# The latent product moved from step 2 to step 4 of each eight, with a second buffer set for one head

### What is the reference?

```python
x = L0_attn_x
xn = _layernorm(x, axis=-1)
s = _L0_attn_ref(xn, ...)
g = _silu(_L0_ffn_ref(xn, ...))
return x + s * g

# inside _L0_attn_ref
q = _rms_norm(x @ wq_a.T, q_norm_w) @ wq_b.T
...
kv_up = _rms_norm(kv_c, kv_norm_w) @ wkv_b.T
...
scores = (jnp.einsum('bshd,bthd->bhst', q_nope, k_nope) + jnp.einsum('bshd,btd->bhst', q_pe, k_pe)) * scale
scores = jnp.where(causal[None, None], scores, jnp.finfo(scores.dtype).min)
probs = jax.nn.softmax(scores, axis=-1)
out = jnp.einsum('bhst,bthd->bshd', probs, v).reshape(b, s, NH * V_DIM)
return out @ wo.T
```

### Which lines change?

The product of a chunk with the latents is issued at step 4 of the next eight instead of step 2. The second head's transposed probabilities get a second set of buffers, so both heads alternate between two sets, and their transposes wait for the product two chunks before. Fillers stand on other steps: "A" at 8 of 16 instead of 12, the output projections at 30, 2, 5, 6, 10, 13, 16, 18 instead of 29, 30, 1, 5, 6, 9, 13, 14, some of the first iteration's too; the drain has seven projections instead of six, three of them ahead of the last chunk's product.

```diff
-    if s % 16 == 12 and pair + 2 < NP:
+    if s % 16 == 8 and pair + 2 < NP:
         out.append(("A", pair + 2))
...
-    if s in (4, 6) and it == 0:
-        out.append(("HT", s // 2 - 2))
+    if s in (4, 5) and it == 0:
+        out.append(("HT", s - 4))
...
-    if s in OUT_STEPS and (it or s >= SPI - 4):
-        out.append(("out", NT * (it if s >= SPI - 4 else it - 1) + OUT_STEPS.index(s)))
+    if s in OUT_STEPS and (it or s >= SPI - 2):
+        out.append(("out", NT * (it if s >= SPI - 2 else it - 1) + OUT_STEPS.index(s)))
...
-FFN_STEPS = [8, 9, 12, 13, 14, 16, 17, 20]
-OUT_STEPS = [29, 30, 1, 5, 6, 9, 13, 14]
+FFN_STEPS = [8, 10, 12, 13, 14, 16, 18, 20]
+OUT_STEPS = [30, 2, 5, 6, 10, 13, 16, 18]
 M_STEPS = [21, 22]
-PV_STEP = 2
+PV_STEP = 4
...
-DRAIN = [("out", NT * (NI - 1) + t) for t in range(2, NT)]
+DRAIN = [("out", NT * (NI - 1) + t) for t in range(1, NT)]
...
-            return PT[ob % 2 if h == 0 else 2]
+            return PT[2 * h + ob % 2]
...
+        PT.append([sb(f"probsT3_{j}", [P, BLOCKS[j], P], f16) for j in range(2)])
...
-                free = ob - 1 if h == 0 else ob
+                free = ob - 1
...
             for j, (kind, i) in enumerate(DRAIN):
-                if j == 2:
+                if j == 3:
                     times_latents(0, NO - 1)
                 fill[kind](0, i)
...
-                if u % 4 == 3 and u // 4 + 1 < NP:
-                    pool.wait_ge(s_wr, W(it, (u + 1) // 4 + 1, GP))
+                if u % 4 == 2 and u // 4 + 1 < NP:
+                    pool.wait_ge(s_wr, W(it, u // 4 + 2, GP))
...
                 drain(0, item)
-                if j == 1:
+                if j == 2:
                     low_latent_out(0, NO - 1)
                 apply_gate(j)
...
-            apply_gate(NT - 2)
             apply_gate(NT - 1)
```

### What did one profiled run look like?

How to read it: one execution, slowest core, us unless ns; L and a number is a source line. 1 busy time by engine, 2 the same in 40 slices (tenths; PEclk the granted TensorE clock), 3 DMA queues, 4 the chain that set the end, 5 groups by cost and what they waited for, 6 DMA issues and landing times. The chain is left out here.

```text
span 573.5 us, 11057 instructions
## 1 busy us (share of the span) xinstructions
PE 476.6 (83%) x3088; PEld 373.9 (65%) x3088; DVE 434.5 (76%) x1350; ACT 390.3 (68%) x1049; POOL 370.0 (65%) x316
## 2 busy tenths in 40 slices
PE   4888789989887988898979988898889988997661
PEld 3766567767674767586747775777567756775540
DVE  6987776498776777778777877687777778886677
ACT  3533475477777767786878778677877778777540
POOL 0646645467676667677777776667767677776057
PEclk9999999999998999999999999899999999998797
DMA  7540064466848675787568665866587758755463
GB/s 288 176 116 1 14 143 96 103 123 138 152 97 174 141 155 97 149 185 142 110 137 192 134 117 120 179 129 123 122 176 152 136 110 155 148 111 102 78 194 146
DMA packets 197681, 76.90 MB, mean 134 GB/s; under 512 B 172816, under 2 KB 189840, under 8 KB 197520
## 3 DMA queue, kind: packets, MB, share of 16 engines
q1 hardware_dynamic: 197216, 75.54, 61.3%
q10 hardware_dynamic: 432, 1.00, 0.4%
HBM read 24.60 MB, written 2.10 MB: 47 GB/s over the span
## 5 line engine op out<-in xcount | busy, mean ns | idle before, releaser
L1062 DVE SCALAR_TENSOR_TENSOR probsHL<-bank,rinv,probsHL 128x128 f16<-128x128 f32 (+3 forms) x256 | 139.9, 546 | 49.3 <-ACT probsHL L685 44.7
L685 ACT ACTIVATE probsHL<-bank,rinv 128x128 f16<-128x128 f32 (+3 forms) x256 | 134.7, 527 | 52.3 <-DVE rinv L1070 40.1
L1054 DVE CUSTOM_DVE_ANT_0 bank<-bank,mask 128x128 f32<-128x128 f32 (+3 forms) x256 | 126.2, 493 | 46.1 <-PE bank L505 45.7
L818 POOL TENSOR_TENSOR ql<-q,qh 128x512 fp32r<-128x512 f32 x64 | 81.8, 1279 | 113.8 <-ACT qh L668 113.8
L674 ACT ACTIVATE bank<-bank,nmax 128x128 f32<-128x128 f32 (+3 forms) x256 | 127.9, 500 | 12.4 <-DVE nmax L1054 12.3
L505 PE MATMUL bank<-kTh,qh 128*128 128x128 f32 (+3 forms) x256 | 96.5, 377 | 26.4 <-DVE probsHL L1062 23.1
L792 POOL TENSOR_TENSOR q<-q,CQ 64x512 f32<-64x512 f32 x60 | 77.3, 1288 | 26.8 <-DMA qs<-q 22.1
L505 PEld LDWEIGHTS bank<-kTh,qh 128*128 128x128 f32 x256 | 48.9, 191 | 69.8 <-DVE probsHL L1062 49.4
L525 PE MATMUL bank<-probsT,ch 128*64 128x256 f16 (+1 forms) x768 | 64.4, 271 | 31.9 <-DMA probsT<-probsHL 31.9
L505 PE MATMUL bank<-kTl,qh 128*128 128x128 f32 (+3 forms) x256 | 83.6, 327 | 0.0
L505 PE MATMUL bank<-kTh,ql 128*128 128x128 f32 (+3 forms) x256 | 83.1, 325 | 0.0
(11 more groups left out here) (122 smaller groups left out, 877.2 us busy)
## 6 DMA issues: line engine op xcount, KB each, us to landing
Wbuf<-in_wp SPq DMA_DIRECT2D x64, 144.0 KB, 3.0
qs<-q SPq DMA_DIRECT2D x120, 64.0 KB, 2.2
Wbuf<-in_wp SPq DMA_DIRECT2D x64, 112.0 KB, 2.7
xin<-in_x SPq DMA_DIRECT2D x8, 256.0 KB, 5.1
probsT<-probsHL SPq DMA_TRANSPOSE x128, 4.0
Wbuf<-in_x SPq DMA_DIRECT2D x1, 2048.0 KB, 10.2
out<-acc SPq DMA_DIRECT2D x8, 256.0 KB, 2.0
Wbuf<-in_wb SPq DMA_DIRECT2D x1, 1024.0 KB, 8.8
```

Source lines behind the costliest of these rows:

```text
L685: act.activation(PN[n // 2 % 4][:, f:f + w], sBank[n % 4][:, 0:w], ACT.Identity, scale=rinv[:, n // 2 % 4, n % 2:n % 2 + 1]).then_inc(s_ph, 1)
L818: pool.tensor_tensor(ql[u % 4][:, :], q32[u % AHEAD][:, :], qh[u % 4][:, :].bitcast(f32), ALU.subtract)\
L1054: dve.tensor_tensor_reduce(sBank[n % 4][:, 0:w], sBank[n % 4][:, 0:w], mask[:, S - w:S], 1.0, -MASKED, ALU.add, ALU.min, nmax[:, n % 8:n % ...
L1062: dve.scalar_tensor_tensor(out=dst[:, f + w:f + 2 * w], in0=sBank[n % 4][:, 0:w], scalar=rinv[:, n // 2 % 4, n % 2:n % 2 + 1], in1=dst[:, ...
```

### How fast was the old version?

| | before |
|---|---|
| time, median of 3 | 580.3 us (576.37 to 580.32) |
| profiled execution | 575.31 us, span 573.5 us |
| PE busy | 476.6 us (83%) |
| DVE busy | 434.5 us (76%) |
| ACT busy | 390.3 us (68%) |
| POOL busy | 370.0 us (65%) |
| mean granted TensorE clock | 0.972 |

### Faster or slower?

The kernel now needs 0.8% less time.

| | before | after |
|---|---|---|
| time, median | 580.3 us | 575.3 us |
| ratio (95% interval) | | 0.992 (0.989 to 0.995) |
| profiled execution | 575.31 us, span 573.5 us | 578.07 us, span 576.3 us |
| PE busy | 476.6 us | 485.6 us |
| mean granted TensorE clock | 0.972 | 0.956 |

The change made the kernel 5 us faster, 0.8%, where some 14 us were forecast. The two profiled executions do not show it: the one of before was among its quickest, at a granted clock of 0.972, while the other executions of before whose clock is known had 0.946 to 0.969.

What follows compares the result with a forecast made beforehand. TensorE was taken to set the pace, dense but for waits for transposes and score banks. Of 31.9 us won back, 13 us went to banks and 5 us to projections, leaving about 14: 580.3 to about 566 us, range 553 to 579.

Steps and rivals of the forecast that it cites:

- some 14 us: Whole kernel: gain left from the 31.9 us transpose wait after 13 us for banks and 5 us for projections.
- The wait for the transposes should vanish.: TensorE before the latent product: wait for the last transposed probabilities, 31.9 us in 32 chunks, forecast to go entirely.
- the two steps won: Transposes before the latent product: two steps of about 1.8 us, some 3.6 us, against a wait never above 1.9 us.
- Fillers only move.: TensorE's steps: no product added or removed; one output projection goes from the steps into the drain, about neutral.
- The bank wait: TensorE waiting for a free score bank: grows from about 0.55 to 0.95 us a chunk, 13 us over 32 chunks.
- The strongest way to the other side: Bank wait takes back all 31.9 us, projections at step 30 wait 1.3 us and more; near 590 us; slower by over 1%: 0.10.
- The output projection at step 30: First projection after the product at step 28: half its wait for high copy and low part exposed, 5 us in eight iterations.

### Why was the prediction wrong?

**The main cause.** The kernel gained 5 us instead of some 14 because SyncE, which issues the transfers, stands waiting in front of a chunk's last two transposes of probabilities and of a rotary swap (the transfer that a query's rotation needs), and filler A, moved from step 12 to step 8 of 16, put this stand there. A is the product that absorbs the key weights into the query weights. The load of the next query weights is issued three steps after A and waits until GpSimd has split the old ones, 3.4 us a time; in the trace SyncE issues nothing meanwhile (284.9 to 288.3 us), so everything behind the load is late. With those loads issued six steps later and nothing else touched, the changed kernel took 545.1 us instead of 575.3, and TensorE's waits for transposes and for the merged weights were gone. The same sort of edit, four steps later, brought the kernel before from 580 to 566.2 us. So the stand cost 13 us before and 30 us after, and without it the change is worth 21 us; these are differences of four measured times, and the 4 to 5 us of the whole change are what is left of the 21 when the stand costs 17 more.

| time, us | loads three steps after A | loads later |
|---|---|---|
| product at step 2, A at 12 (before) | 580 | 566 |
| product at step 2, A at 8 | 624 | 560 to 571 |
| the change, but A at 12 | 582 | 577 |
| the change, A at 8 (after) | 575 | 545 |

**"The wait for the transposes should vanish."** This was the step that failed. It set the two steps won, 3.6 us, against TensorE's longest wait of 1.9 us for transposed probabilities, as if the transposes would go on landing when they had landed. With the product at step 4 and A left at step 12, none of that wait was left among TensorE's waits; with A at step 8, 7.5 of 25.3 us stayed between 150 and 500 us, in pieces of up to 1.8 us, and 9.4 of 31.9 us over the whole span. A's move alone, with the product still at step 2, made single waits of up to 5.7 us and 624 us in all. The two steps were spent on the stand.

**"Fillers only move."** The second half of the same step. The forecast gave A's place no price. It had two. At step 12, once the product's wait is gone, TensorE comes to the next pair's first query too early for GpSimd's split of the rotary weights and waits 11.9 us for it between 150 and 500 us (1.0 before). At step 8 this wait is gone, but the stand is in the wrong place, and through a late swap, GpSimd's rotation, ScalarE's fixed order and VectorE it comes out as 10.0 us of TensorE's waiting for the merged weights, where it was 4.7. Each link of that chain was read in the timeline and not cut by itself; the later loads cut it at its head, and all of it went.

**The bank wait.** TensorE's wait for a free score bank was forecast to grow from 0.55 to about 0.95 us a chunk, 13 us over the span. In the changed kernel it grew from 23.1 to 30.8 us, by 7.7; with the loads later it was 32.3 us, and in the middle 21.9 us over 350 us, at some 13.9 us a chunk (25 chunks) 0.9 us each. So it was right in kind, and somewhat large as a sum. The strongest way to the other side, that the banks would swallow the whole gain, did not come about in the changed kernel; with A at step 12 it did in part, where the bank wait was 41.5 us over the span.

**The output projection at step 30.** Forecast to cost 5 us in eight iterations; its wait for the product's low part grew from 1.9 to 7.5 us over the span, 3.5 us of it in six waits of 0.6 us in the middle. About right.

**The sum.** Forecast were 31.9 us less for the transposes, 13 more for the banks and 5 more for the projections, 14 us of gain. Measured over the span of the two profiled executions were 22.5 less, 7.7 more and 5.6 more, and 5.3 more for the merged weights, for which the forecast had no term: about 4 us of gain in these rows. That this comes so near to the 5 us is in part luck, since the two executions also differ in the clock. The waits of SyncE were in the trace of the kernel before, 34.0 us in ten pieces, and would have shown the risk.

**The sum without the stand.** With the loads later in both, the change brings 566.2 to 545.1 us, so the 14 us were on the low side for a kernel without the stand. This is not the product's move alone: with the loads later and A left at step 12 the changed kernel took 576.9 us, 11 us more than the 566.2. The gain needs both, A at step 8 and the loads out of the way.

**The clock.** The two profiled executions differ by 0.016 in the granted clock and 9 us of busy TensorE. Over the executions the kernels before and after lie in the same range (0.946 to 0.969 and 0.945 to 0.967), so no part of the 5 us can be put down to it. Within a run the clock can add to a long wait: behind a wait of 5.17 us, in the kernel before with A moved alone, it was 0.50, that is 1.2 of 2.4 GHz. The Trainium skill, TensorE: Matmul & The Clock Gate, Part 1, gives 1.2 and 2.4 GHz as the two states that one will see. The stretches here at a granted clock of 0.50 and 1.00 agree.

What stays open: the second set of buffers, the new steps of the output projections and the longer drain were never run alone, so of the 21 us none can be put down to one of them. Nor is it shown why the bank wait is longer with A at step 12.

### What carries over to other kernels?

When a product moves, look at the queue that feeds it: here a load that waited 3.4 us for a semaphore in SyncE's stream delayed every transfer behind it, and moving the work that it waited for moved the stand to a new place in the stream. Read that engine's own waits first, and try a blocking load where its semaphore has long been set; this took 13 us from the kernel before and 30 us from the kernel after, and 5 us from the changed kernel with A at step 12. The Trainium skill, Perfetto Trace Analysis, Optimization Strategy, advises to find the gaps of the engine in question and the instruction that ends them; here that had to be followed over five engines, from TensorE back to SyncE, before the cause showed.

### What did the runs show of the hardware that was not expected?

A transpose of probabilities held SyncE's queue 1.2 to 1.3 us at its issue even when its data were ready (288.77 and 291.17 us in the kernel after), so a stand of 3.4 us was not made up quickly: the swap behind the two transposes went out 3.5 us after its data were ready (289.7 and 293.24 us).

A wait of 1.76 us was followed by some 4 us at a granted clock of 0.59, which adds to its price what the wait itself does not show. The length of the last wait does not settle it: with the loads later, waits of 0.34 and 1.19 us were followed by a clock of 0.50 from 287 to 293 us, while in the kernel before a wait of 1.83 us was followed by 1.00 from 331 to 337 us. What brought the fall is left open.
